# Pair products of four samples in one matmul, with evictions shared by two engines

## The edit

`feat` is padded from 27 to 32 features a sample, so that four samples make 128 columns. One matmul has the four samples as weights (128 columns) and their 4 x 27 features as moving operand. Of its 128 x 108 output the four diagonal blocks of 27 x 27 are wanted: VectorE copies those of samples 0 and 1, ScalarE those of samples 2 and 3. A unit is four such quads instead of 16 x 4 single products, and a tile has eight units, in two halves, instead of two. Two buffers of `gram_ps` alternate as before. The comparisons read the 32-bit indices instead of a converted fp16 copy; the indices come in two parts, each loaded once the comparisons that read it in the block before are done, and behind the loads of the pairs. `gram` and the padding are set to zero at the start.

```diff
-UQ = 16
+UQ = 4
 UNITS = Q // UQ
+HALF = UNITS // 2
+SF = S * NF
 K = (NF - 1) // 2
...
-FIRST_IDS = slice(0, 2 * NB), slice(2 * NB, X * NB)
+IDS = slice(0, 5 * NB), slice(5 * NB, X * NB)
+IDS_USED = 3, NP
...
-        feat = [sb(f"feat{t}", [P, Q, S, NF]) for t in range(TB)]
+        feat = [sb(f"feat{t}", [P, Q, S, FP]) for t in range(TB)]
...
+        def own_block(u, s):
+
+            of = gram_ps[s * FP:s * FP + NF, u % 2, 0:UQ * SF].rearrange("p (q g) -> p g q", g=SF)
+            return of[:, s * NF:(s + 1) * NF, :]
...
-                wait(sp, ids_fp16, b)
-                sp.dma_start(ids32[:, :], idx_cols[b].to_broadcast((P, X * NB))).then_inc(ids_in, 16)
+                for cols, used, loaded in zip(IDS, IDS_USED, ids_in):
+                    wait(sp, onehot_done, NP * (b - 1) + used if not isinstance(b, int) or b else 0)
+                    sp.dma_start(ids32[:, cols], idx_cols[b][:, cols].to_broadcast((P, cols.stop - cols.start)))\
+                      .then_inc(loaded, 16)
...
                 store_block(i - 1)
+                load_block(i - 1)
                 load_ids(i + 1)
-                load_block(i - 1)
                 load_tile(i + 1, 0)
...
-                wait(pe, unit_out, UNITS * T + u - 1)
+                wait(pe, front_out, UNITS * T + u - 1)
+                wait(pe, back_out, UNITS * T + u - 1)
                 for r in range(UQ):
-                    for s in range(S):
-
-                        one = feat[t][:, u * UQ + r, s, :]
-                        last = pe.matmul(gram_ps[s * FP:s * FP + NF, u % 2, r * NF:(r + 1) * NF], one, one,
-                                         start=(r == 0), stop=True, skip_group_check=True)
+                    quad = feat[t][:, u * UQ + r, :, :]
+                    last = pe.matmul(gram_ps[:, u % 2, r * SF:(r + 1) * SF], quad.rearrange("d s f -> d (s f)"),
+                                     quad[:, :, 0:NF], start=True, stop=True)
                 last.then_inc(unit_done, 1)
+
+            def gram_half(b, t, half):
+                for u in range(half * HALF, (half + 1) * HALF):
+                    gram_unit(b, t, u)
...
+            def gram_copy(b, t, half, gram_of):
+
+                T = TB * b + t
+                if half == 0 and t == 0:
+                    wait(act, gram_stored, 2 * 16 * b)
+                    act.wait_ge(gram_zero, 1)
+                for u in range(half * HALF, (half + 1) * HALF):
+                    act.wait_ge(unit_done, UNITS * T + u + 1)
+                    for s in range(2, S):
+                        last = act.activation(gram_of[s * FP:s * FP + NF, :, u * UQ:(u + 1) * UQ], own_block(u, s),
+                                              ACT.Copy)
+                    last.then_inc(back_out, 1)
...
-            def ids_convert(b):
-                dve.wait_ge(ids_in, 16 * (b + 1))
-                wait(dve, onehot_done, NP * b)
-                dve.tensor_copy(ids16[:, :], ids32[:, :]).then_inc(ids_fp16, 1)
-
             def onehots(b, late, g):
                 group = PICKS[late][g]
-                if g or not (isinstance(b, int) and b == 0):
-                    dve.wait_ge(ids_fp16, b + 1)
+                dve.wait_ge(ids_in[0], 16 * (b + 1))
+                if (group.stop - X0) * NB > IDS[0].stop:
+                    dve.wait_ge(ids_in[1], 16 * (b + 1))
                 if g < HOT:
                     wait(dve, group_done, GROUPS * (b - 1) + GROUP_AT["pick", g + NP - HOT] + 1)
                 else:
                     dve.wait_ge(group_done, GROUPS * b + GROUP_AT["pick", g - HOT] + 1)
                 for c in range(VC):
                     last = dve.tensor_scalar(onehot[g % HOT][:, c, 0:len(group) * NB],
-                                             ids16[0:VP, (group.start - X0) * NB:(group.stop - X0) * NB],
+                                             ids32[0:VP, (group.start - X0) * NB:(group.stop - X0) * NB],
                                              const[0:VP, P + c:P + c + 1], None, ALU.is_equal)
...
                 if t == 0:
                     wait(dve, gram_stored, 16 * T)
+                    dve.wait_ge(gram_zero, 1)
                 for u in range(UNITS):
                     dve.wait_ge(unit_done, UNITS * T + u + 1)
-                    dve.tensor_copy(gram_of[:, :, u * UQ:(u + 1) * UQ].rearrange("p g q -> p q g"),
-                                    gram_ps[:, u % 2, 0:UQ * NF].rearrange("p (q g) -> p q g", g=NF))\
-                       .then_inc(unit_out, 1)
+                    for s in range(2):
+                        last = dve.tensor_copy(gram_of[s * FP:s * FP + NF, :, u * UQ:(u + 1) * UQ], own_block(u, s))
+                    last.then_inc(front_out, 1)
...
-            for u in range(2):
-                dve.memset(gram_ps[:, u, :], 0.0).then_inc(pad_zero, 1)
+            for t in range(TB):
+                dve.memset(feat[t][:, :, :, NF:FP], 0.0).then_inc(pad_zero, 1)
+            dve.memset(gram[:, :, :], 0.0).then_inc(gram_zero, 1)
```

More of the change, by code:

```diff
@@ L17 @@
 F32 = mybir.dt.float32
-F16 = mybir.dt.float16
 F32R = mybir.dt.float32r
@@ L161, in tower @@
         rows = [sb(f"rows{t}", [P, R, D]) for t in range(TB)]
-        feat = [sb(f"feat{t}", [P, Q, S, NF]) for t in range(TB)]
+        feat = [sb(f"feat{t}", [P, Q, S, FP]) for t in range(TB)]
         ids32 = sb("ids32", [P, X * NB], I32)
-        ids16 = sb("ids16", [P, X * NB], F16)
         onehot = [sb(f"onehot{h}", [VP, VC, 2 * NB], F32R) for h in range(HOT)]
@@ L193, in tower @@
         bottom_in = [sem(f"bottom_in{t}") for t in range(TB)]
-        ids_in = sem("ids_in")
+        gram_zero = sem("gram_zero")
+        ids_in = [sem(f"ids_in{h}") for h in range(len(IDS))]
         gathered = [[sem(f"gathered{t}_{k}") for k in range(NR)] for t in range(TB)]
@@ L199, in tower @@
         group_out = sem("group_out")
-        first_ids_in = sem("first_ids_in")
-        first_ids_fp16 = sem("first_ids_fp16")
-        ids_fp16 = sem("ids_fp16")
         onehot_done = sem("onehot_done")
         unit_done = sem("unit_done")
-        unit_out = sem("unit_out")
+        front_out = sem("front_out")
+        back_out = sem("back_out")
         gram_stored = sem("gram_stored")
@@ L245, in store_gram @@
             def store_gram(units, gram_of, scratch_of):
-                sp.wait_ge(unit_out, units)
+                sp.wait_ge(front_out, units)
+                sp.wait_ge(back_out, units)
                 sp.dma_start(scratch_of[:, 0:NF, :], gram_of).then_inc(gram_stored, 16)
@@ L273, in _ @@
             sp.dma_start(const[:, :], consts).then_inc(const_in, 16)
-            for cols, loaded in zip(FIRST_IDS, (first_ids_in, ids_in)):
-                sp.dma_start(ids32[:, cols], idx_cols[0][:, cols].to_broadcast((P, cols.stop - cols.start)))\
-                  .then_inc(loaded, 16)
+            load_ids(0)
             load_raw(0)
@@ L430, in block_steps @@
                     elif kind == "gram":
-                        gram_unit(b - step[0], *step)
+                        gram_half(b - step[0], *step)
                     elif kind == "dense":
@@ L435, in _ @@
             pe.wait_ge(const_in, 16)
-            pe.wait_ge(pad_zero, 2)
+            pe.wait_ge(pad_zero, TB)
             block_steps(0, 0, FIRST_STEPS)
@@ L512, in dense_copy, with block_steps @@
                        .then_inc(y_stored, 16)
-            def block_steps(b, late, steps):
+            def block_steps(b, late, steps, last_tile):
                 for kind, *step in steps:
@@ L519, in block_steps @@
                         picks_copy(b, late, *step)
+                    elif kind == "gram":
+                        t, half = step
+                        gram_copy(b - t, t, half, gram[:, :, Q:QB] if t else last_tile)
                     elif kind == "dense":
@@ L532, in _ @@
             for step in FIRST_STEPS:
-                block_steps(0, 0, [step])
+                block_steps(0, 0, [step], gram[:, :, 0:Q])
                 for n in HIGH_AT.get(step, ()):
@@ L538, in _ @@
             with act.Fori(1, LATE) as i:
-                block_steps(i, 0, STEPS)
+                block_steps(i, 0, STEPS, gram[:, :, 0:Q])
                 bottom_copy(i, GROUPS * (i + 1), range(TB))
             with act.Fori(LATE, BLOCKS - 1) as i:
-                block_steps(i, 1, STEPS)
+                block_steps(i, 1, STEPS, gram[:, :, 0:Q])
                 bottom_copy(i, GROUPS * (i + 1), range(TB))
-            block_steps(BLOCKS - 1, 1, LAST_STEPS)
+            block_steps(BLOCKS - 1, 1, LAST_STEPS, gram_last[:, 0, :, :])
             bottom_copy(RUNS - 1, GROUPS * BLOCKS, (1,))
+            for half in range(2):
+                gram_copy(BLOCKS - 1, 1, half, gram_last[:, 1, :, :])
             for layer in (1, 2, 3):
@@ L589, in block_steps @@
             def block_steps(b, late, last_tile):
-                ids_convert(b)
                 for g in range(HOT):
@@ L596, in block_steps @@
                 gram_copy(2 * b, 0, last_tile)
```

(11 more changed lines are left out.)

## What the kernel has to compute

```python
e = jnp.stack([tbl_0[ids[:, 0]], ..., tbl_25[ids[:, 25]]], axis=1)
all_emb = jnp.concatenate([bottom_output[:, None, :], e], axis=1)   # 2048 x 27 x 128
gram = jnp.einsum('bfd,bgd->bfg', all_emb, all_emb)
z = gram[:, _TRIU_I, _TRIU_J]                                       # 351 pairs
h = jnp.concatenate([z, bottom_output], axis=1)
h = jnp.maximum(h @ W_top1 + b_top1, 0.0)                           # 479 -> 512
h = jnp.maximum(h @ W_top2 + b_top2, 0.0)                           # 512 -> 256
y = h @ W_top3
```

## The kernel as it stood

| | before |
|---|---|
| median of 3 runs | 457.04 us (456.88 to 457.63) |
| profiled execution | 455.73 us, span 453.9 us |
| TensorE matmul | 357.7 us busy, 79% |
| TensorE weight load | 315.3 us, 69% |
| VectorE | 225.3 us, 50% |
| ScalarE | 161.4 us, 36% |
| GpSimd | 366.5 us, 81% |
| chain that ended last | GpSimd 70%, DMA 13%, issue 9%, TensorE 3% |

### One profiled run, no edit

How to read it: one execution, slowest core, us unless ns; L and a number is a source line. 1 busy time by engine, 2 the same in 40 slices (tenths; PEclk the granted TensorE clock), 3 DMA queues, 4 the chain that set the end, 5 groups by cost and what they waited for, 6 DMA issues and landing times.

```text
span 453.9 us, 14514 instructions
## 1 busy us (share of the span) xinstructions
PE 357.7 (79%) x6074; PEld 315.3 (69%) x6074; DVE 225.3 (50%) x437; ACT 161.4 (36%) x266; POOL 366.5 (81%) x532
## 2 busy tenths in 40 slices
PE   0574755898978987999589986997679966998876
PEld 0463755897867974988469874986469854987665
DVE  4475646692917473574538391646337380281010
ACT  1223255233333443341533443243334333242522
POOL 6988704888888898888888898889888898888710
PEclk9987679699899997999989998999889988699999
DMA  5444481452128211641147212731146212522320
GB/s 181 140 136 142 136 262 56 140 197 66 42 67 274 64 40 52 227 117 47 46 146 200 58 40 55 280 75 43 46 151 198 55 40 54 172 66 55 107 68 13
DMA packets 41207, 49.41 MB, mean 109 GB/s; under 512 B 20932, under 2 KB 33409, under 8 KB 40150
## 3 DMA queue, kind: packets, MB, share of 16 engines
q1 hardware_dynamic: 32644, 31.68, 22.0%
q0 software_dynamic: 8512, 17.25, 14.4%
q10 hardware_dynamic: 18, 0.01, 0.0%
HBM read 38.42 MB, written 10.49 MB: 108 GB/s over the span
## 4 chain that ended last, share of the span: by engine, by line
POOL 70%; DMA 13%; issue 9%; PE 3%; SPq 2%; ACT 2%; DVE 2%; POOLq 0%
POOL rows L316 51%; POOL spacer L320 19%; DMA work<-tbl 11%; DVE parts L586 1%; PE gram_ps L375 1%; ACT parts L528 1%; SPq L228 1%; PE turn_ps L360 1%; DMA scratch_last<-gram 1%; DMA rows<-tbl,idx 1%; DMA rows<-scratch_last 0%; PE mlp_ps L414 0%; PE turn_ps L346 0%; DVE gram L579 0%; PE mlp_ps L389 0%
## 5 line engine op out<-in xcount | busy, mean ns | idle before, releaser
L316 POOL DMA_INDIRECT rows<-tbl,idx x262 | 264.8, 1011 | 64.8 <-issue 42.9
L568 DVE TENSOR_SCALAR onehot<-ids,const 125x512 fp32r<-125x512 f16 (+1 forms) x384 | 172.1, 521 | 41.1 <-PE turn_ps L360 39.9
L360 PE MATMUL turn_ps<-onehot,parts 125*128 125x256 f32 x1232 | 169.7, 298 | 26.5 <-DVE parts L586 21.0
L360 PEld LDWEIGHTS turn_ps<-onehot,parts 125*128 125x128 f32 x1232 | 159.4, 204 | 32.7 <-issue 14.2
L465 ACT ACTIVATE feat<-turn_ps 128x512 f32<-128x512 f32 (+2 forms) x80 | 80.6, 1024 | 66.3 <-PE turn_ps L346 66.0
L320 POOL MEMSET spacer<- 128x256 f32 x262 | 99.7, 381 | 0.1
L579 DVE COPY gram<-gram_ps 128x432 f32<-128x432 f32 x32 | 29.1, 916 | 142.1 <-PE gram_ps L375 142.1
L346 PE MATMUL turn_ps<-const,rows 128*128 128x128 f32 x278 | 48.0, 295 | 53.8 <-DMA rows<-tbl,idx 52.1
L476 ACT ACTIVATE feat<-turn_ps 128x256 f32<-128x256 f32 (+1 forms) x96 | 45.4, 582 | 99.4 <-PE turn_ps L360 98.9
L346 PEld LDWEIGHTS turn_ps<-const,rows 128*128 128x128 f32 x278 | 33.2, 149 | 62.3 <-issue 41.6
L375 PEld LDWEIGHTS gram_ps<-feat 128*27 128x27 f32 x4096 | 45.5, 110 | 23.2 <-issue 19.0
(11 more groups left out here) (17 smaller groups left out, 53.4 us busy)
## 6 DMA issues: line engine op xcount, KB each, us to landing
ids<-idx_cols SPq DMA_DIRECT2D x7, 1280.0 KB
scratch<-gram SPq DMA_DIRECT2D x7, 864.0 KB, 3.7
work<-tbl SPq DMA_DIRECT2D x10, 500.0 KB
rows<-tbl,idx POOLq DMA_INDIRECT x262, 2.6
scratch<-gram SPq DMA_DIRECT2D x7, 416.0 KB, 5.0
pairs<-scratch SPq DMA_DIRECT2D x84, 29.2 KB
rows<-bottom SPq DMA_DIRECT2D x16, 64.0 KB
ids<-idx_cols SPq DMA_DIRECT2D x1, 1024.0 KB
```

The source lines that it names most:

```text
L316: pool.indirect_dma_start(rows[t][:, j, :], None, tables[TABLE_AT[j - 1]], bass.IndirectOffsetOnAxis(ap=idx[t][:, j - 1:j], axis=0)).then_ ...
L360: last = pe.matmul(turn_ps[:, n % RING, 2 * a:2 * a + 2, :], parts[:, x, m, c, :], onehot[g % HOT][:, c, a * NB:(a + 1) * NB], start=(c == ...
L568: last = dve.tensor_scalar(onehot[g % HOT][:, c, 0:len(group) * NB], ids16[0:VP, (group.start - X0) * NB:(group.stop - X0) * NB], const[0: ...
```

## Timing with the edit

Slower: a run takes 2.1% more time than it did.

The changed kernel takes 466.01 us (median of 8 runs, 464.93 to 467.38) against 456.85 us (454.58 to 457.63): ratio 1.0212, 95% interval 1.0188 to 1.0236. The profiled spans are 465.8 us and 453.9 us, so the two traces have to account for 11.9 us.

A forecast was written before the change was run, and what follows sets the result against it. The prediction took GpSimd's gathers to bound the kernel from 74 us on, with TensorE becoming about as long in the middle blocks. Terms +4, +3, +7 and -3 us made +11 us: 468 us, range 456 to 481 us.

The forecast's parts named there:

- The price of a quad: Pair products on TensorE: two instructions a quad, paced by the 128-column weight load rather than 108 moving columns, 210 ns.
- A tile costs 8 us, 4.6 us more: Pair products of one tile on TensorE, with evictions and handover: 8 us, 4.6 us more than before.
- The 1.0 us a unit: Unit of four quads: 0.75 us for ScalarE's evictions, 1.0 us with the handover through two banks.
- the eviction estimate: ScalarE evicting two blocks of 108 elements a unit: 0.75 us, estimated from 427 ns for 128 elements.
- Block 0's tile +4 us, the last tile +3 us: Dearer products at start and end: block 0's first tile, on the chain, +4 us; the last tile +3 us.
- One us a block for the loop, 7 us: Seven middle blocks: 9.2 us more TensorE work each against 6 to 8 us slack, taken as +1 us each.
- Dropping the conversions, -3 us: Index conversions on VectorE removed: VectorE gets shorter and disturbs GpSimd less, -3 us.
- The way to a faster kernel, 452 us: Integer operands slow GpSimd's fills less, gathers step at 1.44 us, TensorE's slack swallows the quads: about 452 us; faster 0.18.
- the sum by terms: Whole kernel: products +4 us at block 0, +3 us at the last tile, +7 us between; conversions -3 us.

## Review

### Why the prediction was right, and where its terms were off

The forecast was 468 us, slower, with TensorE becoming as long as GpSimd; measured were 466.01 us against 456.85 us. The direction, the mechanism and nearly the total were right, and the terms of the sum were too small on both sides, by 3.3 us for the products and 2.4 us for the dropped conversions. That these nearly cancel, and bring the total within 2 us, is luck.

The main cause: the products of four samples as one 128-column matmul cost TensorE 8.0 us a tile instead of 3.3 us (128.7 and 52.7 us over 16 tiles), and this makes TensorE the limit. With every second of these matmuls left out and all evictions kept, the kernel took 453.45 us and GpSimd bounded it again.

- *The price of a quad: the weight load decides, 210 ns.* Right in kind, somewhat low. Half a tile, 32 instructions, takes 3.58 to 3.91 us at full clock, counted from its start to the start of what follows: 112 to 122 ns an instruction, two to a quad, so 224 to 244 ns. With the moving columns halved to 54, the least was 3.51 us instead of 3.58 us. The Trainium skill, page "TensorE: Matmul & The Clock Gate", section "LDWEIGHTS (loading the stationary operand)", gives the load as its columns divided by 1.2, in ns, whatever the number of rows; for 128 columns that makes, as an estimate, 107 ns. This trace agrees roughly at full clock, where 16 loads in 1.86 us are 116 ns each. At a granted clock of 0.50 it does not: 32 instructions with 54 moving columns took 7.07 us, 221 ns each, and there the measurement decides. The small products of before, with 27 columns in four groups side by side, came every 12 ns (128 in 1.52 us).
- *A tile costs 8 us, 4.6 us more.* It costs 8.0 us, 4.75 us more. The 1.0 us a unit was right, but for a partly wrong reason: it was put down to ScalarE (0.75 us for two evictions) and the handover of the two banks. Two evictions take 0.52 us, and the profile has TensorE waiting 2.5 us for evictions in the whole run, besides pauses of some 0.3 us a tile where ScalarE came late. The eight instructions of a unit alone take 0.92 us: the last tile's eight units took 7.37 us without a pause. The step that failed is the eviction estimate, taken from a 128-column copy into `feat` of 427 ns; a 27 x 108 copy into `gram` takes 254 ns.
- *Block 0's tile +4 us, the last tile +3 us.* Both were too small. From the kernel before with only its index loads and comparisons changed, so without conversions and with the small products, to the changed kernel, it is 5.0 us at the start and 5.0 us at the end. The first half tile ran partly at a granted clock of 0.50 (69 to 72 us) and took 5.58 us instead of 3.7 to 4.1 us. At the end TensorE lags: it reaches the last products 6.9 us after the last gather's start, in the kernel before 3.9 us. The forecast had priced the products and not the lag. It also took the last tile of the kernel before to wait for its evictions; the pause there, 1.93 us, stands in the middle of a unit, and the profile names no wait for it.
- *One us a block for the loop, 7 us.* Right in size: with the conversions gone in both, the stretch of gathers grew from 346.6 to 353.9 us, by 7.3 us.
- *Dropping the conversions, -3 us.* The direction was right and the term too small. With only this part of the change, the small products kept, the kernel took 450.18 us, 6.7 us under the kernel before. Each conversion held up one gather by some 1.1 us (0.7 to 1.4 us), 7.7 us in seven blocks, and the gathers were the chain. The forecast had taken the conversion as time of VectorE, with a little disturbance.
- *The way to a faster kernel, 452 us: comparisons of 32-bit indices slow GpSimd's fills less, and TensorE's slack swallows the quads.* Neither happened. Comparisons are as long as before (599 and 600 ns), and GpSimd's fills as well (381 ns mean in both). GpSimd's gain comes from the missing conversions, and the quads cost 15.8 us.

So the sum by terms was +14 us for the products and -3 us for the conversions; by the spans of the profiled executions it is +17.3 and -5.4 us (453.9 us before, 448.5 us without conversions, 465.8 us with the quads too). By the medians it is +15.8 and -6.7 us. The products add 76 us to TensorE's busy time, and far less to the end: its waits for gathered rows, 52.1 us before, shrank to 12.6 us, and its four other large groups of matmuls became 13.3 us shorter together, at a granted clock of 0.96 on average over the execution instead of 0.925. The split of the 17.3 us into start, gathers and end says where the time shows, not that each part could be had back alone: with the wait in front of the first gathers of block 1 taken away they began 7.8 us sooner, and the kernel took 467.68 us.

### What to carry to other kernels

One large matmul in place of many small ones was no saving here, where the small ones, in four groups side by side, had followed each other faster: count the columns of weights that have to be loaded one behind another, here 128 every 115 ns against 27 every 12 ns, before counting instructions. When an engine off the path gets more work, compare the addition per block with its waits per block, and price the start and the end, where it has no slack, by themselves. And test two changes made together apart: dropping the conversions was worth 6.7 us by itself and was hidden behind the loss of the quads.

### What the runs showed that was not expected

- A 1.5 us conversion on VectorE stopped a gather on GpSimd for all of its remaining time: 2.10 us instead of 0.95 us. Fills of GpSimd's spacer beside a comparison took up to some 0.5 us instead of 0.33 us, whether the comparison read fp16 or int32.
- From 120 us on, in stretches of 52 to 66 us, the granted clock was 1.00 throughout in the changed kernel, whose TensorE hardly paused, and 0.87 to 1.00 in the kernel before, whose TensorE waited for rows.
- Weight loads followed the granted clock: with the moving columns halved to 54, 32 instructions with 128 columns of weights took 3.88 us at 1.00 and 7.07 us at 0.50.
